# Outer product in two 64-row halves, one set of pair rows, two sets of field rows, and work spread over a body

## The chip, the cores and the metric

One core of one Trainium2 chip. The metric is the time of one execution on the device, in microseconds (us); the median of three runs before the change is 696.62 us (695.99 to 697.70).

## What is computed

A recommender tower for 512 examples. Of each example 39 embedding rows of 16 numbers are looked up in 39 tables (X0: 512 x 39 x 16). Three layers follow, each an interaction with X0 (a compressed interaction network), and every layer's output is summed over the 16 columns:

```
Xi = X0
for W, b in ((W0, b0), (W1, b1), (W2, b2)):       # 128 outputs each
    Xi = einsum('hjk,bjd,bkd->bhd', W.reshape(H, 39, Xi.shape[1]), X0, Xi) + b
    res.append(Xi.sum(axis=2))
```

The 384 sums and a dense context of 16 numbers go through a small network (400 to 512, 512 to 256, 256 to 1, with relu) to one number for each example.

## The kernel before, in words

**Groups.** 512 examples are 16 groups of 32 (NG, GB); a group is 512 columns (example, d), four tiles of 128 (TG). Each group is one "body" for every engine; bodies 1 to 12 run in a loop of two.

**Layer 0** (M in the order lists, line 422) uses the symmetry of the pairs: seven chunks of 117 rows, each the product of a row block `xa` and a shifted block `xb`, multiplied by GpSimd (line 658; in the prologue by VectorE) and accumulated by TensorE in `ps_x1`. ScalarE makes `x1_hi` (line 573), VectorE `x1_lo` (line 664) and the sum over d (line 667), ScalarE `x1f` (line 581). Chunk 0 of the next group may overwrite `ps_x1` only after `x1f`: line 421.

**Layer 1** has two parts. For 32 of the 39 fields, a slot L (lines 444 to 446) multiplies a tile of x1 with 512 columns of weights (four fields), in three matmuls of split precision, into one PSUM bank; 8 slots are a tile and 32 a group. What comes out must be scaled by the embedding of its field and added up into `acc`. KIND says who: of the kinds V, ScalarE scales the bank in place (line 596) and VectorE adds it (line 706); of the kinds D, VectorE multiplies and adds in four instructions (line 697). Then line 713 (R) folds four fields of `acc` into `x2`. For the other seven fields GpSimd multiplies `xr` (a field's row on all partitions) with `x1f` (line 810), TensorE multiplies it with the weights (B, line 430), and VectorE adds the result (F, line 721).

**Layer 2** only needs sums over d. So TensorE forms for each tile of eight examples the outer product of x2 and the embeddings (O, line 452): `x2` is 128 rows (example, d) by 128, and `embd` holds the embeddings on a block diagonal, 8 blocks of 40 columns, 320 in all. ScalarE copies it to `outer` (line 587). The weights of layer 2 are applied once for all groups in the tail (lines 526 to 537), and the last network follows.

**Embeddings.** GpSimd gathers rows (line 797); SP writes them to DRAM by field (`xt`, spread, lines 292 to 299), reads them back as `xa`, `xb` and `emb_t` (fetch, lines 301 to 310), as `xr` (repeat, line 315), and makes the diagonal of `embd` by eight transfers (line 321). TensorE transposes `emb_t` of 40 rows (E, line 410) and ScalarE copies it to `embs` (line 566).

**What sets the order.** Every engine's order in a body is a list sorted by due times in slots: `in_a_body`, `chain_order`, `pe_order`, `act_order`. A step due after slot 31 is done in the next body, for the group before. GpSimd's order is the string POOL_ORDER, SP's is written out. Slots, O, B and E each take one of seven PSUM banks `y` in turn (`BANKED`); N is an empty place that makes their number a multiple of seven. `bank_free` (line 383) waits for the reader of the bank's last use, and steps backward by seven places over an N.

```
M_AT, M_FIRST = [0.6 + 2 * c for c in range(NCH)], [14.6 + 2 * c for c in range(NCH)]
B_AT = [14, 18, 22, 26]
O_AT, O_ACT = [19.8, 23.8, 29.3, 37.3], [20.7, 24.7, 30.7, 38.7]
X1_ACT, X1_DVE, X1F_ACT = 14.6, 16, 16.6
```

In body 0 the M stand late (M_FIRST), with x1_hi, x1_lo and x1f at 28.6, 29.2 and 30.6. `xb` and `xa` have two sets, `xr` one. `repeat(g)` is the first thing in SP's body g, and waits until B of the group before is done.

## Time and profile before

| | |
|---|---|
| median of three runs | 696.62 us |
| the profiled execution | 695.85 us, its span 694.0 us, mean granted TensorE clock 0.995 |
| busy share of the span | TensorE 94%, weight loads 70%, VectorE 78%, ScalarE 71%, GpSimd 64% |
| transfers | 73.83 MB, 106 GB/s on average |

The span is from the first to the last instruction; the profiled execution is one of the program, and its time of 695.85 us holds 1.85 us around the span. Engines are PE (TensorE; PEld its weight loads), DVE (VectorE), ACT (ScalarE), POOL (GpSimd) and SP. A timeline row gives start and duration in us, engine, line and operation, and in brackets how long the engine was idle before it and what released it. TensorE's matmuls are pipelined and their ends are modelled, so distances between starts say what a matmul costs, durations don't. An fp32 matmul is two rows (two passes), a split-precision one is one row.

### The profile page before, as it was taken

To read this page: it belongs to the slowest core of one execution; us is meant where nothing else is said; L and a number is where in the kernel's file an instruction comes from. 1 tells how busy PE (TensorE), PEld (TensorE's weight loads), DVE (VectorE), ACT (ScalarE), POOL (GpSimd) and SP (SyncE) were. 2 spreads that over 40 slices of the span, in tenths; PEclk is the share of its full clock that TensorE was granted. 3 is DMA by queue.
4 is the path that set the end of the run, shared out by engine and by line. 5 is a ranking of instruction groups with operands and counts; after the bars stand their busy time and mean duration, and the time that the engine had idled before them with its cause. 6 is when DMAs were issued, how large, how long until landed. Compare 5 with 4: busy or idle time off the path is not lost.

```text
span 694.0 us, 13011 instructions
## 1 busy us (share of the span) xinstructions
PE 655.3 (94%) x3004; PEld 488.6 (70%) x3004; DVE 541.3 (78%) x1104; ACT 489.7 (71%) x1703; POOL 445.4 (64%) x410
## 2 busy tenths in 40 slices
PE   0388999999999999999999999999999999989998
PEld 0156678686878777777878686877777777867563
DVE  2565679888888888888889888888888888898641
ACT  0273677787777777787877787777777787887641
POOL 5788887776778676767778777767775624050320
PEclk9998999999999999999999999999999999999999
DMA  6664642636463353535362737364554633181000
GB/s 217 151 127 104 164 129 65 132 105 118 118 119 118 95 141 67 154 68 141 73 138 78 124 111 118 118 111 126 93 144 71 163 53 60 29 256 56 0 1 0
DMA packets 83100, 73.83 MB, mean 106 GB/s; under 512 B 49265, under 2 KB 52209, under 8 KB 82818
## 3 DMA queue, kind: packets, MB, share of 16 engines
q1 hardware_dynamic: 77954, 72.21, 43.6%
q0 software_dynamic: 5120, 1.32, 2.5%
q8 instruction: 10, 0.16, 0.1%
q14 instruction: 16, 0.13, 0.1%
HBM read 70.25 MB, written 1.94 MB: 104 GB/s over the span
## 4 chain that ended last, share of the span: by engine, by line
PE 87%; POOL 6%; issue 2%; DMA 2%; SPq 1%; DVE 1%; ACT 1%; POOLq 0%; DVEq 0%
PE y L444 16%; PE y L445 16%; PE y L446 16%; PE y L430 14%; PE ps_x L422 13%; PE y L452 5%; POOL rows L797 4%; DMA xr<-xt 2%; PE y L526 2%; POOL xr L810 1%; PE y L504 1%; PE y L547 1%; PE y L537 1%; PE y L535 1%; PE y L536 1%
## 5 line engine op out<-in xcount | busy, mean ns | idle before, releaser
L596 ACT ACTIVATE y<-y,embs 128x128 f32<-128x128 f32 x1536 | 421.9, 365 | 111.1 <-PE y L446 102.5
L706 DVE TENSOR_TENSOR acc<-y,acc 128x512 f32<-128x512 f32 x384 | 265.1, 690 | 52.2 <-ACT y L596 35.0
L444 PE MATMUL y<-w_hi,x_hi 128*128 128x512 f32 x512 | 270.5, 528 | 2.7 <-ACT embs L566 1.2
L810 POOL TENSOR_TENSOR xr<-xr,x1f 128x512 f32<-128x512 f32 x112 | 142.7, 1288 | 95.8 <-DMA xr<-xt 94.7
L445 PE MATMUL y<-w_lo,x_hi 128*128 128x512 f32 x512 | 201.3, 393 | 0.0
L446 PE MATMUL y<-w_hi,x_lo 128*128 128x512 f32 x512 | 201.2, 393 | 0.0
L797 POOL DMA_INDIRECT rows<-in_table,idx x160 | 156.3, 977 | 42.7 <-issue 27.2
L658 POOL TENSOR_TENSOR xb<-xb,xa 117x512 f32<-117x512 f32 x105 | 133.3, 1289 | 43.6 <-DMA xb<-xt 42.6
L422 PE MATMUL ps_x<-xb,w0s 117*128 117x512 f32 x224 | 116.9, 608 | 32.4 <-DVE xb L658 28.2
L444 PEld LDWEIGHTS y<-w_hi,x_hi 128*128 128x128 f32 x512 | 96.8, 189 | 48.1 <-issue 18.4
L430 PEld LDWEIGHTS y<-w1b,xr 128*128 128x128 f32 x896 | 120.0, 192 | 13.0 <-POOL xr L810 1.6
L445 PEld LDWEIGHTS y<-w_lo,x_hi 128*128 128x128 f32 x512 | 97.3, 190 | 39.8 <-issue 25.5
L430 PE MATMUL y<-w1b,xr 128*128 128x128 f32 x896 | 121.7, 276 | 1.2 <-POOL xr L810 1.2
L446 PEld LDWEIGHTS y<-w_hi,x_lo 128*128 128x128 f32 x512 | 96.4, 188 | 22.4
L422 PEld LDWEIGHTS ps_x<-xb,w0s 117*128 117x128 f32 x224 | 43.1, 194 | 46.0 <-issue 30.2
L697 DVE SCALAR_TENSOR_TENSOR acc<-y,embs,acc 128x128 f32<-128x128 f32 x256 | 72.1, 344 | 3.3
L713 DVE TENSOR_REDUCE x<-acc 128x128 f32<-128x512 f32 x64 | 68.2, 1066 | 6.0
L697 DVE SCALAR_TENSOR_TENSOR acc<-y,embs,b1z 128x128 f32<-128x128 f32 x256 | 71.5, 342 | 0.6 <-PE y L446 0.6
L452 PE MATMUL y<-embd,x 128*128 128x320 f32 x126 | 44.2, 433 | 0.0
L838 POOL TENSOR_TENSOR x_lo<-xb,x_hi 128x256 fp32r<-128x256 f32 x13 | 10.1, 779 | 40.1 <-ACT x_hi L642 40.1
L587 ACT COPY outer<-y 128x320 f32 (+1 forms) x64 | 30.0, 469 | 2.8 <-PE y L515 2.7
L775 DVE TENSOR_TENSOR w_lo<-outer,w_hi 128x512 fp32r<-128x512 f32 x26 | 19.4, 791 | 10.5 <-ACT w_hi L644 10.5
(64 smaller groups left out, 255.5 us busy)
## 6 DMA issues: line engine op xcount, KB each, us to landing
xr<-xt SPq DMA_DIRECT2D x112, 256.0 KB, 7.5
xb<-xt SPq DMA_DIRECT2D x112, 234.0 KB
xa<-xt SPq DMA_DIRECT2D x16, 234.0 KB
rows<-in_table,idx POOLq DMA_INDIRECT x160
xb<-in_w SPq DMA_DIRECT2D x1, 2496.0 KB, 15.5
outer<-in_w SPq DMA_DIRECT2D x1, 2048.0 KB, 10.6
embd<-embs SPq DMA_DIRECT2D x128, 10.0 KB
xt<-rows SPq DMA_DIRECT2D x80, 20.0 KB
```

What stands on the lines that cost most here:

```text
L422: nc.tensor.matmul(ps_x1[:, :], w0s[0:PP, c, :], xb[0:PP, par, c, :], start=(c == 0), stop=(c == NCH - 1)).then_inc(s_l0, 1)
L430: mm = nc.tensor.matmul(bank(("B", t, 0))[:, 0:H], xr[:, i, t * P:(t + 1) * P], w1b[:, i, :], start=(i == 0), stop=(i == NB - 1))
L444: nc.tensor.matmul(o, hi, w_hi[:, c], start=True, stop=False)
L445: nc.tensor.matmul(o, hi, w_lo[:, c], start=False, stop=False)
L446: nc.tensor.matmul(o, lo, w_hi[:, c], start=False, stop=True).then_inc(s_y, 1)
L452: nc.tensor.matmul(ps[:, 0:TB * NJ], x2[:, t, :], embd[:, par, t, :, :].rearrange("p b j -> p (b j)"), start=True, stop=True).then_inc(s_o ...
L596: last = nc.scalar.mul(ps[:, c], ps[:, c], embs[:, par, t, f + i:f + i + 1])
L658: return eng.tensor_tensor(xb[0:PP, par, c, :], xb[0:PP, par, c, :], xa[0:PP, par, :], ALU.mult)
L697: nc.vector.scalar_tensor_tensor(out=a[:, c], in0=ps[:, c], scalar=embs[:, par, t, f + i:f + i + 1], in1=b1z[:, min(i, 1), :] if prev is N ...
L706: nc.vector.tensor_tensor(a, ps[:, :], a, ALU.add).then_inc(s_chain, 1)
L797: nc.gpsimd.indirect_dma_start(out=rows[:, par, i, :], out_offset=None, in_=table, in_offset=bass.IndirectOffsetOnAxis(ap=idx[:, par, i:i ...
L810: nc.gpsimd.tensor_tensor(xr[:, i, :], xr[:, i, :], x1f[:, :], ALU.mult).then_inc(s_prodb, 1)
```

## The change

Five things are changed together.

1. **O in halves** (O and Q). Rows 0 to 63 and 64 to 127 of `x2` are two matmuls of 160 columns, into two neighbouring banks; `embd` has four blocks of 40 columns for each half. ScalarE's copy reads both banks at once.
2. **Buffers.** `xr` has two sets, fetched a body ahead; `xa` and `xb` have one set, and chunk c is fetched as soon as M of chunk c of the group before has read it. SP's order in a body is now spread, repeat for the next group, fetch, diagonal.
3. **Due times.** M stand 4.3 slots apart from 0.6 to 26.4, x1_hi, x1_lo and x1f at 28.2, 28.8 and 30.0, B at 14, 22, 30 and 38 (that of tile 3 in the next body), O at 19.8, 26.8, 35.8 and 43.8, E at 19.5 right ahead of O of tile 0. Four N are spread over the body; it has 49 bank places instead of 42. Body 0 keeps its late M, and the last body has its own list, in which B and O aren't late.
4. **KIND** is VVDVVVDV instead of DVVVDVVV; a V that comes first adds to a bias row of 512 columns.
5. **GpSimd's order** multiplies chunks 5 and 6 at the start of the next body, ahead of the fields.

TensorE's order in a middle body (a quote marks a step of the group before, B4 stands for four fields and B3 for three):

```
before: L0 M0 L1 L2 M1 L3 L4 M2 L5 O3' L6 M3 L7 L8 M4 L9 L10 M5 L11 L12 M6 L13 B4 L14 L15 B3 L16 L17 B4
        L18 L19 B3 O0 L20 L21 B4 L22 L23 B3 O1 L24 E L25 B4 L26 L27 B3 L28 L29 O2 L30 L31 N
after:  L0 M0 L1 L2 L3 O2' Q2' L4 M1 L5 B4' L6 L7 B3' N L8 L9 M2 L10 L11 O3' Q3' L12 L13 M3 B4 L14 L15 B3 N
        L16 L17 M4 L18 L19 E O0 Q0 L20 L21 B4 L22 M5 L23 B3 N L24 L25 L26 M6 O1 Q1 L27 L28 L29 B4 L30 L31 B3 N
```

The core of the diff:

```diff
-KIND = "DVVVDVVV"
+KIND = "VVDVVVDV"
 NV = KIND.count("V")
 YB = 7
-E_AT, E_ACT = 24.5, 24.5
-M_AT, M_FIRST = [0.6 + 2 * c for c in range(NCH)], [14.6 + 2 * c for c in range(NCH)]
-B_AT = [14, 18, 22, 26]
+TH = TB // 2
+LAG_V = 1.1
 B_PARTS = [(-0.3, range(0, 4)), (1.7, range(4, NB))]
-O_AT, O_ACT = [19.8, 23.8, 29.3, 37.3], [20.7, 24.7, 30.7, 38.7]
-X1_ACT, X1_DVE, X1F_ACT = 14.6, 16, 16.6
-X1_ACT_FIRST, X1_DVE_FIRST, X1F_ACT_FIRST = 28.6, 29.2, 30.6
-LAG_V = 1.1
-FIN_AT = [15, 19, 23, 27]
-def in_a_body(at):
-    return sorted((x % SG, x < SG, what) for x, what in at)
-def chain_order(x1_at):
-    at = [(x1_at, ("X", 0, 0))]
+MIDDLE = dict(m=[0.6 + 4.3 * c for c in range(NCH)], x1=(28.2, 28.8, 30.0), b=[14, 22, 30, 38],
+              f=[15, 23, 31, 39], o=[19.8, 26.8, 35.8, 43.8], e=19.5, n=[7.9, 15.9, 23.9, 31.9])
+FIRST = dict(MIDDLE, m=[14.6 + 2 * c for c in range(NCH)], x1=(28.6, 29.2, 30.6))
+LAST = dict(MIDDLE, b=[14, 18, 22, 26], f=[15, 19, 23, 27], o=[19.8, 24.8, 29.8, 40])
+O_ACT = 1.3
...
-POOL_ORDER = ("GG" + "FG" * 4 + "F" * 3 + "P" + "GP" * 4 + "PP")
-POOL_FIRST = ("F" * NB + "Q" * NCH + "G" * QF + "P" * NCH)
+POOL_ORDER = "ppFFFGFFGFFGPGPGPGPGPGGG"
+POOL_FIRST = "F" * NB + "Q" * NCH + "PGPGPGPGPG" + "G" * 5
...
-        xa = sb("xa", [P, 2, GC])
-        xb = sb("xb", [P, 2, NCH, GC])
-        xb_flat = xb[:, :, :, :].rearrange("p a c n -> p (a c n)")
-        xr = sb("xr", [P, NB, GC])
+        xa = sb("xa", [P, GC])
+        xbr = sb("xbr", [P, 3, NCH, GC])
+        xb = xbr[:, 0, :, :]
+        xr = [xbr[:, 1 + par, 0:NB, :] for par in range(2)]
...
-        embd = sb("embd", [P, 2, TG, TB, NJ])
+        embd = sb("embd", [P, 2, TG, TH, NJ])
...
+        def banks_of_outer(g, t, own):
+            if isinstance(g, int) and g == NG - 1 and own and t == TG - 1:
+                i, j = last_outer
+            else:
+                i, j = bank_number(g, ("O", t, 0), own), bank_number(g, ("Q", t, 0), own)
+            assert j == i + 1
+            return y_all[:, i:j + 1, 0:TH * NJ]
...
+                first = isinstance(g, int) and g == 0
+                if not first:
+                    if isinstance(g, int) and g == 1:
+                        sp.wait_ge(s_prod_first, NCH)
+                    else:
+                        sp.wait_ge(s_prod, count(g, NCH, -NCH))
+                    sp.sem_inc(s_sp_passed)
+                sp.dma_start(xa[0:PP, :], rows_at(19, 0)).then_inc(s_ab[0], 16)
                 for c in range(NCH):
-                    sp.dma_start(xb[0:PP, par, c, :], rows_at(XBASE[c], 1)).then_inc(s_ab[par][c], 16)
+                    if not first:
+                        sp.wait_ge(s_l0, count(g, NCH, c + 1 - NCH))
+                        sp.sem_inc(s_sp_passed)
+                    sp.dma_start(xb[0:PP, c, :], rows_at(XBASE[c], 1)).then_inc(s_ab[c], 16)
+                if not (isinstance(g, int) and g < 2):
+                    sp.wait_ge(s_unit, count(g, 1, -1))
+                    sp.sem_inc(s_sp_passed)
                 sp.dma_start(emb_t[0:NF, par, :],
...
-                    sp.dma_start(embd[p, par, :, b, :], embs[p, par, :, :]).then_inc(s_embd, 16)
+                    sp.dma_start(embd[p, par, :, b % TH, :], embs[p, par, :, :]).then_inc(s_embd, 16)
...
-                if not (isinstance(g, int) and g == 0):
-                    sp.wait_ge(s_yb, count(g, TG, 0))
-                    sp.sem_inc(s_sp_passed)
-                    repeat(g)
                 if there(g + 2):
                     sp.wait_ge(s_rows[par], loads(g, par, 16 * QF) + 16 * QF)
                     sp.sem_inc(s_sp_passed)
                     spread(g + 2, par)
+                if there(g + 1):
+                    if not (isinstance(g, int) and g == 0):
+                        sp.wait_ge(s_yb, count(g, TG, 0))
+                        sp.sem_inc(s_sp_passed)
+                    repeat(g + 1, 1 - par)
+                if there(g + 2):
                     sp.wait_ge(s_xt, count(g, 96, 3 * 96))
-                    sp.wait_ge(s_l0, count(g, NCH, NCH))
-                    sp.sem_inc(s_sp_passed)
-                    sp.wait_ge(s_unit, count(g, 1, 1))
                     sp.sem_inc(s_sp_passed)
                     fetch(g + 2, par)
                 if there(g + 1):
                     sp.wait_ge(s_embs, count(g, 1, 2))
+                    sp.wait_ge(s_embd, count(g, 16 * TB, 16 * TB))
...
-            def outer_product(g, par, t, ps):
-                pe.wait_ge(s_chain, chained(g, TILE_CHAIN[t][-1]))
-                if t == 0:
-                    pe.wait_ge(s_embd, count(g, 16 * TB, 16 * TB))
-                nc.tensor.matmul(ps[:, 0:TB * NJ], x2[:, t, :],
-                                 embd[:, par, t, :, :].rearrange("p b j -> p (b j)"),
-                                 start=True, stop=True).then_inc(s_outer, 1)
+            def outer_half(g, par, t, half, ps):
+                if half == 0:
+                    pe.wait_ge(s_chain, chained(g, tile_chain(g, t)[-1]))
+                    if t == 0:
+                        pe.wait_ge(s_embd, count(g, 16 * TB, 16 * TB))
+                p = slice(half * TH * D, (half + 1) * TH * D)
+                mm = nc.tensor.matmul(ps[:, 0:TH * NJ], x2[p, t, :],
+                                      embd[p, par, t, :, :].rearrange("p b j -> p (b j)"),
+                                      start=True, stop=True)
+                if half:
+                    mm.then_inc(s_outer, 1)
...
+                to = outer[:, :, bass.ds(n * TB, TB)].rearrange("p j (h b) -> p j h b", h=2)
+                nc.scalar.copy(to, ps.rearrange("p h (b j) -> p j h b", b=TH)).then_inc(s_outer_sb, 1)
...
+            def add(g, par, t, k, ps):
+                a = acc[:, t % 2, :]
+                prev = previous(g, ("V", t, k))
                 dve.wait_ge(s_scaled, count(g, TG * NV, SCALED_AT[t, k]))
-                after(g, previous(("V", t, k)))
-                nc.vector.tensor_tensor(a, ps[:, :], a, ALU.add).then_inc(s_chain, 1)
+                if prev is None:
+                    acc_free(g, t)
+                else:
+                    after(g, prev)
+                nc.vector.tensor_tensor(a, ps, b1z[:, :] if prev is None else a, ALU.add).then_inc(s_chain, 1)
...
+                    elif what == "p" and there(g + 1):
+                        pairs(g + 1, order.count("P") + i)
```

## Rows read from the trace of the kernel before

**Rows 1.** The page, part 4: the chain of work that ended last.

```profile
PE 87%; POOL 6%; issue 2%; DMA 2%; SPq 1%; DVE 1%; ACT 1%; POOLq 0%; DVEq 0%
```

**Rows 2.** Windows of group 6's body and group 15's; columns in the first line.

```profile
core 0: us, PE busy (x) PEld busy (x) DVE busy (x) ACT busy (x) POOL busy (x), PEclk, DMA share, GB/s
273.06:310.21 37.15, 37.15 (x179) 28.70 (x179) 31.44 (x67) 28.86 (x104) 27.81 (x25) 1.00 0.45 111
604.41:638.26 33.85, 32.09 (x161) 25.32 (x160) 30.27 (x65) 27.55 (x102) 9.00 (x7) 1.00 0.60 172
```

**Rows 3.** TensorE timeline, group 6's body: start, duration, line, count.

```profile
272.21 0.39 PE L444 MATMUL y<-w_hi,x_hi 128*128 128x512 f32 x1
...
272.89 1.02 PE L422 MATMUL ps_x<-xb,w0s 117*128 117x512 f32 x2
...
274.45 0.40 PE L444 MATMUL y<-w_hi,x_hi 128*128 128x512 f32 x1
...
276.69 0.70 PE L452 MATMUL y<-embd,x 128*128 128x320 f32 x2
...
277.93 1.02 PE L422 MATMUL ps_x<-xb,w0s 117*128 117x512 f32 x2
...
286.22 1.05 PE L430 MATMUL y<-w1b,xr 128*128 128x128 f32 x8
...
287.80 0.40 PE L444 MATMUL y<-w_hi,x_hi 128*128 128x512 f32 x1
...
299.36 0.40 PE L446 MATMUL y<-w_hi,x_lo 128*128 128x512 f32 x1
299.68 0.44 PE L410 MATMUL y<-ident,emb_t 40*128 40x40 f32 x4
...
300.86 1.05 PE L430 MATMUL y<-w1b,xr 128*128 128x128 f32 x8
```

**Rows 4.** TensorE timeline in the tail, around the 16-row product.

```profile
642.83 1.12 PE L504 MATMUL y<-ctx_sb,xb 16*128 16x512 f32 x2
643.79 1.02 PE L504 MATMUL ps_x<-ctx_sb,xb 16*128 16x512 f32 x2
644.65 1.02 PE L504 MATMUL y<-ctx_sb,xb 16*128 16x512 f32 x2
645.60 1.13 PE L526 MATMUL y<-outer,xb 128*128 128x512 f32 x2
646.56 1.02 PE L504 MATMUL y<-outer,xb 128*128 128x512 f32 x2
```

**Rows 5.** TensorE timeline, end of group 0's body; idle time and releaser in brackets.

```profile
78.19 0.39 PE L446 MATMUL y<-w_hi,x_lo 128*128 128x512 f32 x1
...
84.52 1.10 PE L422 MATMUL ps_x<-xb,w0s 117*128 117x512 f32 x2 [0.44 <-ACT x1f L581]
```

**Rows 6.** ScalarE timeline, end of group 0's body.

```profile
78.62 1.11 ACT L596 ACTIVATE y<-y,embs 128x128 f32<-128x128 f32 x4 [0.44 <-PE y L446]
79.63 0.71 ACT L573 ACTIVATE x_hi<-ps_x,bias 128x512 fp32r<-128x512 f32 x1
...
83.69 0.69 ACT L581 ACTIVATE x1f<-ps_x,bias 128x512 f32<-128x512 f32 x1 [0.65 <-DVE z L667]
84.27 0.42 ACT L587 COPY outer<-y 128x320 f32<-128x320 f32 x1
```

**Rows 7.** VectorE timeline, end of group 0's body.

```profile
79.28 0.29 DVE L721 TENSOR_TENSOR acc<-y,acc 128x128 f32<-128x128 f32 x1 [1.97 <-PE y L430]
...
81.27 1.13 DVE L697 SCALAR_TENSOR_TENSOR acc<-y,embs,acc 128x128 f32<-128x128 f32 x4
82.31 0.74 DVE L664 SCALAR_TENSOR_TENSOR x_lo<-ps_x,bias,x_hi 128x512 fp32r<-128x512 f32 x1
82.97 0.68 DVE L667 TENSOR_REDUCE z<-ps_x 128x32 f32<-128x512 f32 x1
```

**Rows 8.** The page, part 5: VectorE's add of a scaled slot.

```profile
L706 DVE TENSOR_TENSOR acc<-y,acc 128x512 f32<-128x512 f32 x384 | 265.1, 690 | 52.2 <-ACT y L596 35.0
```

More of the change, by code:

```diff
@@ L86 @@
-CHAINS, LATE = sum(done), done[0]
-TILE_CHAIN = [[w for _, _, w in sorted((not own, x, w) for x, own, w in CHAIN if w[0] != "X" and w[1] == t)]
-              for t in range(TG)]
-def chained(g, what, before=0):
-    n, alone, own = CHAIN_AT[what]
-    if isinstance(g, int) and own and g == 0:
-        return alone - before
-    if isinstance(g, int) and not own and g == NG - 1:
-        return NG * CHAINS - LATE + alone - before
-    return count(g, CHAINS, n - before - LATE + (0 if own else CHAINS))
@@ new lines, in act_order, with in_bodies, late, own @@
+def act_order(at):
+    steps = [(t * NS + k, ("V", t, k)) for t in range(TG) for k in range(NS) if KIND[k] == "V"]
+    steps += [(at["e"] + 0.5, ("E", 0, 0)), (at["x1"][0], ("X", 0, 0)), (at["x1"][2], ("Y", 0, 0))]
+    return steps + [(s + O_ACT, ("O", t, 0)) for t, s in enumerate(at["o"])]
+def in_bodies(order):
+    def late(at):
+        return [(x - SG, False, what) for x, what in order(at) if x >= SG]
+    def own(at):
+        return [(x, True, what) for x, what in order(at) if x < SG]
+    def sort(steps):
+        return [(mine, what) for x, mine, what in sorted(steps)]
+    return {"first": sort(own(FIRST) + late(MIDDLE)), "middle": sort(own(MIDDLE) + late(MIDDLE)),
+            "last": sort([(x, True, what) for x, what in order(LAST)] + late(MIDDLE))}
@@ new lines, in body_of, with there @@
+def body_of(g):
+    return {0: "first", NG - 1: "last"}.get(g, "middle") if isinstance(g, int) else "middle"
+def there(g):
+    return not isinstance(g, int) or 0 <= g < NG
+PE_ORDER, ACT_ORDER, CHAIN = in_bodies(pe_order), in_bodies(act_order), in_bodies(chain_order)
+BANKED = {kind: [(what, own) for own, what in steps if what[0] in "LOQEN" or what[0] == "B" and what[2] == 0]
+          for kind, steps in PE_ORDER.items()}
+assert all(len(BANKED[kind]) % YB == 0 for kind in ("first", "middle"))
@@ new lines, with late_in_body, bank_number, chain_counts @@
+assert [w for w, _ in BANKED["first"]] == [w for w, _ in BANKED["middle"]]
+def late_in_body(what):
+    return (what, False) in BANKED["middle"]
+def bank_number(g, what, own):
+    return BANKED[body_of(g)].index((what, own)) % YB
+def chain_counts(kind):
+    counts, n = {}, 0
+    for own, what in CHAIN[kind]:
+        if kind == "first" and not own:
+            continue
+        n += {"D": 4, "X": 0}.get(what[0], 1)
+        counts[own, what] = n
+    return counts, n
+CHAIN_AT = {kind: chain_counts(kind)[0] for kind in CHAIN}
@@ new lines, with tile_chain @@
+CHAINS = chain_counts("middle")[1]
+LATE = CHAINS - chain_counts("first")[1]
+def tile_chain(g, t):
+    own = [what for mine, what in CHAIN[body_of(g)] if mine and what[0] != "X" and what[1] == t]
+    after = [what for mine, what in CHAIN["middle"] if not mine and what[1] == t]
+    return own if body_of(g) == "last" else own + after
+def chained(g, what, before=0):
+    own = (True, what) in CHAIN_AT[body_of(g)]
+    body = g if own else g + 1
+    n = CHAIN_AT[body_of(body)][own, what] - before
+    return n if isinstance(body, int) and body == 0 else count(body, CHAINS, n - LATE)
@@ L456, in step @@
             def step(g, par, own, what):
                 kind, a, i = what
+                of, of_par = (g, par) if own else (g - 1, 1 - par)
+                if not there(of):
+                    return
                 if kind == "L":
                     bank_free(g, what)
-                    slot(g, par, a, bank(what)[:, :])
+                    slot(g, par, a, bank(g, what))
                 elif kind == "E" and there(g + 1):
                     bank_free(g, what)
-                    transposes(g + 1, 1 - par, bank(what))
+                    transposes(g + 1, 1 - par, bank(g, what))
@@ L600, in body @@
                 act.wait_ge(s_embs, count(g, 1, 1))
[L601 removed]
+                for own, (kind, a, k) in ACT_ORDER[body_of(g)]:
                     if kind == "V":
```

277 lines of the change are left out of this document (124 added, 153 removed).

## The prediction

> **What bounds the kernel now.** Read the chain of waits first [rows 1]: 87% of the span is TensorE, nearly all of it lines 444 to 452 and 422. The windows say where [rows 2]: in an unrolled body (group 6, 273.06 to 310.21 us) TensorE is busy 37.15 of 37.15 us, VectorE 31.44, ScalarE 28.86, GpSimd 27.81, at full clock. Busy alone doesn't make it the bound, so I price the body by distances between starts in the TensorE timeline [rows 3]. A slot's three matmuls (272.21 to 272.89) take 0.68; I use 0.685. A pair chunk M with a slot takes 1.56 (272.89 to 274.45), so M is 0.875. The outer product O with a slot takes 1.24 (276.69 to 277.93), O 0.555. Four fields of B with a slot take 1.58 (286.22 to 287.80), so 0.895, 0.224 a field or 0.112 a pass with its weight load; B of a tile (7 fields) is 1.57. The transposes E with a slot, after the last matmul before them, span 1.50 (299.36 to 300.86): less 0.685 and that matmul's 0.23, E is 0.585. Sum of a body: 32 slots 21.92, 7 M 6.12, 4 B 6.27, 4 O 2.22, E 0.585 = 37.12 of 37.15. So 14 middle bodies have nothing to gain from smoother buffers or better order. Only fewer TensorE microseconds help, and anything added to TensorE, or any wait of it, is paid 14 times.
>
> **The halves.** The same x2 and embd rows are used, 64 at a time; each half streams 160 columns instead of 320. All four passes (two for each fp32 half) can't cost more than one after the other, 0.555 as now, nor less than two halves wholly side by side, 0.27. Between them I take 0.45: the row nearest in form is B [rows 3], where a weight load and its pass follow each other every 0.112, and two halves have four loads, though only half the columns each. The load count is the part which halving doubles.
>
> **The change of shape.** A matmul with fewer rows stands twice in the trace among full ones. In the tail [rows 4] the 16-row product starts at 642.83, the next at 643.79: 0.96 where the pair behind it takes 0.86 (643.79 to 644.65). The way back costs 645.60 − 644.65 = 0.95 and then 0.96: 0.09 and 0.10 over 0.86, together 0.19. E (40 rows) starts 0.32 after the matmul before it instead of 0.23 [rows 3], again 0.09 late before its exposed load. So 0.19 a way, 0.38 for going and returning. For a part which isn't in 64-row form in this trace I bound this by 0 (64 rows count as the full form) and 0.46. I take 0.38 since both examples agree. The Trainium skill, "TensorEngine Tiling (Array Packing)", section Key Properties, says that changing the tiling mode drains the engine; by that rule the price is paid at each O that stands among full-height matmuls, and the trace's late starts agree.
>
> In a middle body the new order is O of tile 2 of the group before, O of tile 3, then E directly followed by O of tile 0, then O of tile 1. Three stand alone: 0.38 + 0.45 = 0.83 instead of 0.555, +0.275 each. One shares E's switch: 0.45 instead of 0.555, −0.105. Body: +0.72.
>
> **The pair chunks spread out.** M now runs from slot 0.6 to 26.4 instead of 12.6, so the layer-0 result is complete only five and a half slots before the next body's M0 overwrites it. The path is: ScalarE scale of slot 27, scale of slot 28, copy of O, x1_hi; VectorE x1_lo, sum; ScalarE x1f; M0 (line 421 waits for it). Today the body 0 has such a late order. From the last matmul of slot 27 (78.19 [rows 5]): the scale starts 0.43 later (78.62), the next step 1.01 after it (79.63) [rows 6]; a second scale 1.01; O's copy 0.42 (84.27); x1_hi its whole 0.71 (79.63), x1_lo to sum 0.66 (82.31 to 82.97), sum to x1f 0.72 (83.69), x1f to M0 0.83 (84.52) [rows 5 to 7]. Sum 5.79. Meanwhile TensorE has 0.23, slots 28 and 29 1.37, four fields 0.895, slots 30 and 31 1.37, three fields 0.67, slot 0 0.685 = 5.22. M0 waits 0.57; I take 0.55. The bounds are 0 (shorter copies, better overlap) and 0.9 (one more ScalarE queueing of about 0.3). x1_lo is ready at 4.3, slot 0 wants it at 4.5: no wait there. Behind M0 on TensorE stands the rest of the body, so it is paid in full.
>
> **Buffers and queues, costed at nothing.** Seven banks serve 49 places instead of 42 in a body (a second bank for O, four empty places instead of one). The nearest case is the second half of tile 2, which takes slot 31's bank: VectorE's steps from x1_lo (3.6 us after slot 27's last matmul, by the sum above) to that slot's add are x1_lo 0.66, sum 0.6, two adds at 0.69, four multiply-adds 1.13, fields 0.29, one add 0.69 [rows 7, 8]: 8.3 or 8.4. TensorE wants the bank after M0's start 5.8, M0 0.875, three slots 2.06 and the way into the first half, 0.3: 9.0. Thin but covered; were the cover gone, each 0.1 us is 1.4 us in all. One set of xb means that chunk c of group g+2 is fetched only after M of g+1 has read it, with a whole body before use; the field rows, now fetched a body ahead, no longer wait. GpSimd keeps its 24 steps and 27.81 busy of 37.15 [rows 2]. SP issues the same 30 transfers. diagonal(g+1) now stands behind the fetch of chunk 6, after slot 26.4, and is needed in the next body's slot 19.8. First adds to b1z are the same VectorE instruction.
>
> **Body 0 and the end.** Body 0 gives B of tile 3 (−1.57) and O of tile 2 (−0.555) to body 1, which hands its own on; one O shares E (−0.105), one stands alone (+0.275). The wait at its end falls from today's 1.45 (78.19 to 84.52 is 6.33; TensorE work in it, 0.23, three fields, five slots and one O, is 4.88) to 0.55: −0.90. Sum −2.86. The last body takes what moved: 21.92 + 5 B 7.85 + 5 O at 0.83 = 33.9 against 33.85 measured [rows 2], where early slots wait for VectorE today; those gaps now hold B. VectorE's 30.27 stays under it. +0.1, and the last O +0.3.
>
> **Sum.** 14 × (0.72 + 0.55) = 17.8; −2.9; +0.4: +15.3 on the profiled 695.85 = 711.2. The median 696.62 lies 0.8 above that execution. I say 711.0, for shares of the wait that may be covered. My ends for this case: 0.27 for the halves gives a body +0.0, with the wait 0.55: about 701; 0.555, a switch of 0.46 and a wait of 0.9: about 722.
>
> **Rivals.**
> *Halves side by side at no switching cost: faster.* The order E, O would then hide nothing either; O costs 0.27, body −1.14 + 0.55 = −0.59, times 14 = −8.3. Body 0: −2.12 − 0.57 − 0.90 = −3.6. The last body drops to VectorE's pace, about −1.5, the last O −0.3: total −13.7, 683. Against it: the late starts in rows 3 and 4. For it: no 64-row half is in this trace, and E's 0.585 also holds its four loads. The Trainium skill, "TensorE: Matmul & The Clock Gate", section The mechanism, states that matmuls on different row groups overlap with starts some 4 ns apart; by that rule the stream term is the 0.27 end. No row here has two row groups at once. Chance 0.15.
> *Side by side, switch paid, M0's wait covered.* Halves 0.27, body 0.0, body 0 −2.12 − 0.19 − 1.45 = −3.8: 693. Needs two good ends. Chance 0.12. With part of the wait left it lies within 0.3% of no change, 0.06.
> *The forecast.* Chance 0.55.
> *A serial ring of transfers: slower still.* M6 at slot 26.4 releases chunk 6, the fetch lands, GpSimd multiplies chunk 6 and only then its seven field products, of which four are due at slot 13.7. GpSimd idles 9.3 us a body [rows 2], so this decides only if fetch and queueing take over some 9 us more than counted. A miss of 2 us is 28 in all, on top of the forecast: 739. Chance 0.12.
> That the change does nothing isn't separate: it would need the halves at 0.555, no switch and no wait.
>
> **Numbers.** A measurement of this kernel can't tell apart less than about 0.3%, 2.1 us. Faster 0.27, same 0.06, slower 0.67. The range reaches to 684 (leaving out below it part of the first rival) and 722 (leaving out the ring): 0.07 and 0.12 outside. The slower cases alone: 701 to 722.
>
> **What will show it.** Middle bodies 38.4 us apart. O with a slot among full matmuls about 1.5 instead of 1.24; E to the end of O shorter than their present sum. M0's row with an idle of about 0.5 released by x1f, line 421. The wait of GpSimd for xr gone, that for xb perhaps larger, without a TensorE wait behind it. Body 0 about 2.8 shorter, the last about equal. The forecast is wrong if O with a slot takes under 1.24, or if TensorE waits for GpSimd in middle bodies.

## The result, and the profile after

| | before | after |
|---|---|---|
| median | 697.16 us (4 runs, 695.99 to 698.41) | 723.25 us (4 runs, 721.69 to 726.44) |
| ratio | | 1.038, 95% interval 1.034 to 1.042 |
| the profiled execution | 695.85, span 694.0 | 726.44, span 724.6, mean clock 0.981 |

The change makes the kernel 3.8% slower. The forecast was slower by 2% (711.0, range 684 to 722), so the sign is right and the size isn't: the median lies above the range. The page of the kernel after, parts 1 and 4 and two groups of part 5:

```profile
PE 672.3 (93%) x3132; PEld 483.1 (67%) x3132; DVE 540.1 (75%) x1104; ACT 488.6 (67%) x1703; POOL 443.9 (61%) x410
...
PE 48%; POOL 29%; issue 15%; ACT 4%; DVE 3%; DMA 0%; POOLq 0%; DVEq 0%; ACTq 0%; SPq 0%
...
L721 POOL TENSOR_TENSOR xbr<-xbr,xa 117x512 f32<-117x512 f32 x105 | 134.4, 1290 | 127.0 <-DMA xbr<-xt 125.7
...
L522 PE MATMUL y_all<-embd,x 64*128 64x160 f32 x256 | 36.0, 347 | 0.4 <-DMA embd<-embs 0.4
```

The chain was 87% TensorE and is now 48% TensorE and 29% GpSimd [rows 1]. That is a sign that somewhere GpSimd's work ends last, though it is busy only 61% of the span. Where, the windows tell: one body each of group 1 and group 7, from its first M to the next, and the last body, group 15's, which has no M, from about the place where one would stand to the tail.

```profile
core 0: us, PE busy (x) PEld busy (x) DVE busy (x) ACT busy (x) POOL busy (x), PEclk, DMA share, GB/s
82.86:137.24 54.38, 46.27 (x186) 32.95 (x187) 28.27 (x60) 27.02 (x96) 41.26 (x39) 0.82 0.46 91
327.46:365.40 37.94, 37.61 (x187) 27.99 (x187) 31.52 (x67) 28.78 (x105) 27.26 (x25) 1.00 0.48 109
631.00:666.07 35.07, 34.31 (x183) 26.07 (x183) 30.77 (x67) 27.69 (x101) 8.68 (x7) 1.00 0.30 113
```

A body of the middle takes 37.94 instead of 37.15 [rows 2], which is +0.79 where +1.27 was forecast. One body, that of group 1, takes 54.38, and its clock is 0.82. The whole difference of the spans, 30.6 us, falls into pieces between the first M of each body (84.52 before [rows 5], 82.86 after):

| | before | after | difference |
|---|---|---|---|
| up to the first M of group 1 | 84.52 | 82.86 | −1.7 |
| body of group 1 | 37.46 | 54.38 | +16.9 |
| bodies of groups 2 to 13 | 445.98 | 455.84 | +9.9 |
| bodies of groups 14 and 15 | 70.30 | 72.99 | +2.7 |
| tail | 55.7 | 58.5 | +2.8 |

The tail's part belongs in the main to the profiled execution: its matmuls show rows of 1.9 to 2.1 us where others show 1.02 for some 7 us, at the lower clock level. That execution is also 3.2 us above the median.

**Inside a middle body.** TensorE's timeline of the kernel after:

```profile
301.40 0.39 PE L514 MATMUL y_all<-w_hi,x_lo 128*128 128x512 f32 x1
...
302.19 0.50 PE L512 MATMUL y_all<-w_hi,x_hi 128*128 128x512 f32 x1
...
303.68 1.02 PE L492 MATMUL ps_x<-xbr,w0s 117*128 117x512 f32 x2
...
311.26 0.39 PE L514 MATMUL y_all<-w_hi,x_lo 128*128 128x512 f32 x1
311.58 0.37 PE L480 MATMUL y_all<-ident,emb_t 40*128 40x40 f32 x3
...
313.81 1.05 PE L498 MATMUL y_all<-w1b,xbr 128*128 128x128 f32 x8
...
326.71 0.40 PE L514 MATMUL y_all<-w_hi,x_lo 128*128 128x512 f32 x1
327.46 1.10 PE L492 MATMUL ps_x<-xbr,w0s 117*128 117x512 f32 x2 [0.35 <-ACT x1f L645]
```

O alone (left out, at 301.71): from the last matmul before it (301.40) to the M behind two slots (303.68) is 2.28; less that matmul's 0.23 and two slots of 0.685, O takes 0.68 instead of 0.555. With the forecast's 0.38 for the change of shape, the halves themselves take 0.295, almost the side-by-side end of 0.27. That is a difference and no row of its own; experiment 12 measures the halves without the 0.38. E with O: the matmul before E starts at 311.26, so to 313.81 it is 2.55, less 0.23 and 1.37, 0.95; before it was 0.585 + 0.555 = 1.14. M0: from 326.71 to 327.46 is 0.75, less 0.23, 0.52 of waiting, released by x1f. Body: 3 × 0.12 − 0.19 + 0.52 = +0.69 of the measured 0.79. The remaining 0.1 isn't in a row of its own; experiment 3 below takes it away together with the wait.

**The body of group 1.** GpSimd's timeline, kernel after:

```profile
53.52 8.71 POOL L721 TENSOR_TENSOR xbr<-xbr,xa 117x512 f32<-117x512 f32 x7
81.54 1.27 POOL L721 TENSOR_TENSOR xbr<-xbr,xa 117x512 f32<-117x512 f32 x1 [19.32 <-DMA xbr<-xt]
...
103.63 3.70 POOL L871 TENSOR_TENSOR xbr<-xbr,x1f 128x512 f32<-128x512 f32 x3
```

and the same place in the kernel before:

```profile
62.80 0.98 POOL L797 DMA_INDIRECT rows<-in_table,idx  x1 [0.81 <-POOL idx L793]
...
75.03 8.70 POOL L658 TENSOR_TENSOR xb<-xb,xa 117x512 f32<-117x512 f32 x7
...
86.95 1.29 POOL L810 TENSOR_TENSOR xr<-xr,x1f 128x512 f32<-128x512 f32 x1
```

Before, ten gathers (62.80 to 75.02) filled the time in which the pair rows of group 2 came in, and their products began without a wait. After, POOL_FIRST puts the first pair product ahead of the gathers: GpSimd stands idle for 19.32 us, and gathers, the last products and the field products all follow 16.7 us late (86.95 to 103.63). SP's part in it, kernel after:

```profile
64.77 5.41 SPq L382 DMA_DIRECT2D xbr<-xt  x7
70.39 1.46 SPq L366 DMA_DIRECT2D xa<-xt  x1
71.96 9.14 SPq L372 DMA_DIRECT2D xbr<-xt  x7
```

The seven transfers of group 1's field rows are now issued ahead of the pair rows. Chunk 0 is issued at 71.96 (68.05 before), and the product that waits for it starts 9.6 us later (81.54), while the DMA engines' share is 1.01 (70 to 78 us) and 0.83 (78 to 86). TensorE meets the late field products in the middle of the body:

```profile
104.95 0.49 PE L498 MATMUL y_all<-w1b,xbr 128*128 128x128 f32 x2 [3.76 <-POOL xbr L871]
...
110.64 0.80 PE L498 MATMUL y_all<-w1b,xbr 128*128 128x128 f32 x2 [2.46 <-POOL xbr L871]
```

Two shorter waits stand between these (0.73 and 0.42) and one behind them (0.42, at 115.52): 7.8 us in all. Much of the rest is the clock: behind them, from 110 to 120 us, the granted clock is 0.53, near the lower level of 1.2 GHz, and from 82.86 to 95 it is 0.76, right behind a wait of 3.21 at M0. At those clocks 10 and 12.14 us hold 5.3 and 9.2 us of full-speed work: 7.6 us lost. With the 0.8 that every body pays, 16.2 of the 16.9 us are accounted for.

### The profile page after: what moved, and what is told of

The parts are those of the page before. It is cut to its first block, busy times and chain, and to the rows that moved or that the text cites. A ratio compares the mean times of both kernels' runs of the same rounds, so it can differ in the third digit from the quotient of the medians.

```text
span 724.6 us, 13452 instructions
## 1 busy us (share of the span) xinstructions
PE 672.3 (93%) x3132; PEld 483.1 (67%) x3132; DVE 540.1 (75%) x1104; ACT 488.6 (67%) x1703; POOL 443.9 (61%) x410
## 4 chain that ended last, share of the span: by engine, by line
PE 48%; POOL 29%; issue 15%; ACT 4%; DVE 3%; DMA 0%; POOLq 0%; DVEq 0%; ACTq 0%; SPq 0%
POOL rows L858 12%; PE y_all L512 9%; POOL xbr L871 8%; POOL xbr L721 8%; PE y_all L514 8%; PE y_all L513 8%; PE ps_x L492 7%; PE y_all L498 6%; PE y_all L522 2%; ACT y_all L660 2%; PE y_all L570 2%; PE y_all L590 2%; DVE acc L775 1%; PE y_all L611 1%; DVE z L730 1%
## 5 line engine op out<-in xcount | busy, mean ns | idle before, releaser
L660 ACT ACTIVATE y_all<-y_all,embs 128x128 f32<-128x128 f32 x1536 | 418.2, 356 | 161.8 <-PE y_all L514 161.6
L775 DVE TENSOR_TENSOR acc<-y_all,acc 128x512 f32<-128x512 f32 x320 | 220.9, 690 | 66.4 <-ACT y_all L660 57.1
L512 PE MATMUL y_all<-w_hi,x_hi 128*128 128x512 f32 x512 | 252.8, 494 | 4.1 <-ACT embs L630 1.2
L721 POOL TENSOR_TENSOR xbr<-xbr,xa 117x512 f32<-117x512 f32 x105 | 134.4, 1290 | 127.0 <-DMA xbr<-xt 125.7
L514 PE MATMUL y_all<-w_hi,x_lo 128*128 128x512 f32 x512 | 202.9, 396 | 0.0
L513 PE MATMUL y_all<-w_lo,x_hi 128*128 128x512 f32 x512 | 202.4, 395 | 0.0
L871 POOL TENSOR_TENSOR xbr<-xbr,x1f 128x512 f32<-128x512 f32 x112 | 140.7, 1284 | 31.1 <-ACT x1f L645 30.6
L762 DVE SCALAR_TENSOR_TENSOR acc<-y_all,embs,acc 128x128 f32<-128x128 f32 x512 | 144.2, 344 | 19.7 <-PE y_all L514 13.6
L498 PEld LDWEIGHTS y_all<-w1b,xbr 128*128 128x128 f32 x896 | 121.2, 192 | 26.6 <-POOL xbr L871 10.7
L498 PE MATMUL y_all<-w1b,xbr 128*128 128x128 f32 x896 | 124.1, 278 | 7.9 <-POOL xbr L871 7.8
```

The costliest lines, as they stand in the source:

```text
L498: mm = nc.tensor.matmul(ps[:, 0:H], xr[par][:, i, t * P:(t + 1) * P], w1b[:, i, :], start=(i == 0), stop=(i == NB - 1))
L512: nc.tensor.matmul(o, hi, w_hi[:, c], start=True, stop=False)
L513: nc.tensor.matmul(o, hi, w_lo[:, c], start=False, stop=False)
L514: nc.tensor.matmul(o, lo, w_hi[:, c], start=False, stop=True).then_inc(s_y, 1)
L660: last = nc.scalar.mul(ps[:, c], ps[:, c], embs[:, par, t, f + i:f + i + 1])
L721: return eng.tensor_tensor(xb[0:PP, c, :], xb[0:PP, c, :], xa[0:PP, :], ALU.mult)
```

## The experiments

All against the kernel before on the same chip. Ratios carry their 95% interval. Distances are between first M's of neighbouring bodies.

**1. gathers_first**: the changed kernel with GpSimd's first body in another order.

```diff
-POOL_FIRST = "F" * NB + "Q" * NCH + "PGPGPGPGPG" + "G" * 5
+POOL_FIRST = "F" * NB + "Q" * NCH + "G" * QF + "P" * 5
```

> The changed kernel, but GpSimd's order in body 0 does its ten gathers ahead of the five pair products. Start theory: most of the excess over the forecast is one chain at the start. GpSimd waits 19.3 us for the pair rows of group 2 with the gathers queued behind that wait, so the field products of group 1 start at 103.6 us and TensorE stands for them in body 1. With the gathers inside the wait, field products start at about 91, body 1 (M0 to M0) falls from 54.4 to about 39, the time from 723.3 to about 708. Rival (the middle bodies carry the excess): body 1 is only a symptom, middle bodies stay at 37.95 and the time falls by less than 5 us.

Measured: 714.02 us, ratio 1.023 (1.019 to 1.027). Group 1's body falls from 54.4 to 39.6, though it starts 1.7 later (84.52). So the order of GpSimd's first body costs some 9 us in all. The body doesn't win all it could: GpSimd still waits 6.66 for chunk 0, and three middle bodies are now 38.9 to 39.0 instead of 37.95, with waits of 0.7 us for field products.

**2. x1_early**: M 4 slots apart instead of 4.3, and layer 0's results taken two slots earlier.

```diff
-MIDDLE = dict(m=[0.6 + 4.3 * c for c in range(NCH)], x1=(28.2, 28.8, 30.0),
+MIDDLE = dict(m=[0.6 + 4 * c for c in range(NCH)], x1=(26.2, 26.8, 28.0),
```

> The changed kernel, but in bodies 1 to 15 the seven M stand 4 slots apart instead of 4.3, and x1_hi, x1_lo and x1f are due two slots earlier. If M0 waits for x1f alone (0.5 us at each body's start), the wait goes and a middle body falls from 37.95 to about 37.45, 7 us in all (716). Rival: another reader stands close behind (a PSUM bank, VectorE's chain) and the body stays above 37.8.

Measured: 724.83, ratio 1.039 (1.036 to 1.043). M0's wait is gone, but the body is 38.04 to 38.09, not 37.45: the wait has moved, as the rival had it. First TensorE's timeline, then ScalarE's:

```profile
172.74 0.50 PE L512 MATMUL y_all<-w_hi,x_hi 128*128 128x512 f32 x1 [0.46 <-ACT outer L652]
```

```profile
171.69 0.69 ACT L645 ACTIVATE x1f<-ps_x,bias 128x512 f32<-128x512 f32 x1 [0.19 <-DVE z L730]
172.27 0.42 ACT L652 COPY outer<-y_all 128x320 f32 x1
```

The slot at 172.74 wants the bank of O of tile 1; its copy stands behind x1f on ScalarE.

**3. x1f_behind_o**: the same, with x1f 0.2 of a slot later, behind that copy.

```diff
-x1=(28.2, 28.8, 30.0)
+x1=(26.2, 26.8, 28.2)
```

> x1_early, but x1f is due 0.2 slots later, so that ScalarE's copy of the outer product of tile 1 stands ahead of it. In x1_early M0's wait for x1f was gone and slot 31 waited 0.46 us for that copy, which stood behind x1f. If these two are all that stood in the way, both waits go and a middle body falls from 38.05 to about 37.5, the time to about 716. Rival: the next reader takes their place and the body stays above 37.9.

Measured: 717.77, ratio 1.028 (1.026 to 1.030), bodies of 37.30 to 37.32. Both waits are gone, and 37.94 − 37.31 = 0.63 with them. The total gains 5.5 and not 14 × 0.63 = 8.8: three bodies take 37.9 to 38.0, and the first M of group 1 is 1.2 us later (84.03). What is left over the 37.15 of before, 0.16, is the outer products: 3 × 0.12 − 0.19 = 0.17. The middle body is thereby accounted for.

**4. same_rows**: both halves read rows 0 to 63, so nothing can run on two row groups. The kernel leaves out rows 64 to 127 of `x2` and `embd`; the number and size of its matmuls are the same.

```diff
-                p = slice(half * TH * D, (half + 1) * TH * D)
+                p = slice(0, TH * D)
```

> The changed kernel, but both halves of the outer product read rows 0 to 63 of x2 and of embd, so the second half of each eight examples is computed from the wrong rows. Everything else is the same: two matmuls of 160 columns, two banks, one change of shape. If the halves owe their short time to running side by side on two row groups, this makes them run one after the other: an O standing alone rises from 0.675 to about 0.93 us, the middle body by 4 x 0.25 to about 38.95, the time by about 15 us (738). Rival: the passes were short because of half the columns alone, and nothing changes (below 0.05 an O).

Measured: 740.07, ratio 1.060 (1.056 to 1.063), bodies 39.01: +1.07, 0.265 for each O. In its timeline of TensorE, an O (left out between these rows) is as much longer:

```profile
257.64 0.39 PE L514 MATMUL y_all<-w_hi,x_lo 128*128 128x512 f32 x1
...
258.70 0.50 PE L512 MATMUL y_all<-w_hi,x_hi 128*128 128x512 f32 x1
```

From 257.64 to 258.70 is 1.06, against 0.79 (301.40 to 302.19) with the halves on different rows: a difference of 0.27, one half's two passes. So the halves do run side by side. The Trainium skill, "TensorE: Matmul & The Clock Gate", section The mechanism, says that matmuls on different row groups overlap and start some 4 ns apart. The trace agrees: the first matmuls of the two halves start 6 ns apart (301.715 and 301.721), and both halves take 0.295 against 0.56 when they share rows.

**5. whole_o**: O in one matmul of 128 rows by 320 columns again, all else of the change kept.

```diff
-        embd = sb("embd", [P, 2, TG, TH, NJ])
+        embd = sb("embd", [P, 2, TG, TB, NJ])
...
+                nc.tensor.matmul(ps[:, 0:TB * NJ], x2[:, t, :],
+                                 embd[:, par, t, :, :].rearrange("p b j -> p (b j)"),
+                                 start=True, stop=True).then_inc(s_outer, 1)
```

> The changed kernel with the outer product whole again: one matmul of 128 rows and 320 columns into one bank (the bank of the second half stays empty), a diagonal of eight blocks, and no change of shape. From the distances between starts: three lone O fall from 0.675 to 0.555, E with O of tile 0 rises from 0.95 to 1.14. Body 37.95 becomes about 37.8, the time about 2.5 us less (721). Rival (the forecast's terms, 0.83 for a lone O and 0.45 beside E): body down 0.7, the time by 11 us to 712.

Measured: 724.38, ratio 1.038 (1.035 to 1.040). Most bodies are 37.74, 0.20 less than with halves; some are 38.1 to 39.0 with waits for GpSimd, and group 1's is 54.3 as before. The total doesn't tell the two forms of O apart: what the body wins is lost to bodies in which GpSimd is late.

**6. e_apart**: the transposes one slot later, so that they don't stand next to an O.

```diff
-e=19.5
+e=20.6
```

> The changed kernel, but the transposes E stand one slot behind the outer product of tile 0 instead of right ahead of it, so TensorE goes to few-row form and back five times in a body instead of four. If a change of shape costs about 0.19 us each way, a middle body rises by 0.3 to 0.38 (37.95 to about 38.3) and the time by about 5 us (728). Rival: there is no such price, E and O each cost their own matmuls, and the body stays within 0.05 of 37.95.

Measured: 729.44, ratio 1.044 (1.042 to 1.048), bodies 38.27, +0.33 for one more change of shape there and back. The Trainium skill, "TensorEngine Tiling (Array Packing)", section Key Properties, says that a change of the tiling mode drains the engine; in this case the price is 0.33 here and 0.38 by rows 4.

**7. repeat_early**: group 1's field rows are issued in the prologue, behind the fetch of group 1, and no more in body 0.

```diff
-                    repeat(g + 1, 1 - par)
+                    if not (isinstance(g, int) and g == 0):
+                        repeat(g + 1, 1 - par)
...
             fetch(1, 1)
+            repeat(1, 1)
```

> The changed kernel, but the field rows of group 1 (seven transfers of 256 KB) are issued once in the prologue, behind the fetch of group 1, instead of in SP's body 0 ahead of the pair rows of group 2. GpSimd's order stays as changed. Start theory, in its cause: GpSimd's 19.3 us wait for the pair rows comes from their place behind those seven transfers on SP (5.4 us of issue) and in the transfer engines. Then the wait falls to about 10 us, field products of group 1 start near 94 instead of 103.6, body 1 falls from 54.4 by about 9 to 45, the time to about 714. Rival: the wait is set by the products of group 1 (62.2 us), before which the row buffer isn't free, and by the fetch alone; then the wait stays above 16 us and the time above 720.

Measured: 721.80, ratio 1.035 (1.033 to 1.037). GpSimd still waits 17.90 us for chunk 0. The seven transfers now delay what stands behind them earlier on: diagonal(0), for which the first O waits 10.3 us, then the writing of group 2's rows (71.5), then the fetch (75.9 instead of 70.4). Taking them out of body 0 didn't take them off SP's path. The rival's numbers came (a wait above 16, a time above 720), but its cause didn't: group 1's products are done at 62 to 63 us, and the fetch is held up by SP's own queue.

**8. fetch_first**: in body 0 the pair rows of group 2 are fetched ahead of the field rows of group 1.

```diff
-                if there(g + 1):
-                    if not (isinstance(g, int) and g == 0):
-                        sp.wait_ge(s_yb, count(g, TG, 0))
-                        sp.sem_inc(s_sp_passed)
+                if there(g + 1) and not (isinstance(g, int) and g == 0):
+                    sp.wait_ge(s_yb, count(g, TG, 0))
+                    sp.sem_inc(s_sp_passed)
                     repeat(g + 1, 1 - par)
...
                     fetch(g + 2, par)
+                if isinstance(g, int) and g == 0:
+                    repeat(1, 1)
```

> Only the order on SP in body 0: the seven transfers of group 1's field rows are issued behind the fetch of group 2's pair chunks instead of ahead of them. Theory (the first product of body 0 waits 19.3 us for chunk 0 since the chunk stands behind seven long field transfers in SP's order and in the DMA queues): the wait falls to 6 to 11, body 1 from 54.4 to 40 to 44, total 708 to 713. Rival (the DMA engines' bandwidth is what is short: from 78 to 86 us they were 90 to 100% busy, and both sets of rows have to come): the chunks land earlier, but the field rows, now last, make the field products and so the late steps of body 1 wait instead; body 1 stays at 50 or more, total 719 to 724.

Measured: 714.97, ratio 1.025 (1.022 to 1.029). GpSimd's wait halves:

```profile
73.13 1.28 POOL L721 TENSOR_TENSOR xbr<-xbr,xa 117x512 f32<-117x512 f32 x1 [9.84 <-DMA xbr<-xt]
```

but group 1's body takes 47.7, where the theory wanted 40 to 44. The field products start at 95.26 instead of 103.63, still 8 us later than before, as long as the gathers stand behind that wait. The total is 8.3 us better and sits between the two expectations: putting right the order of SP or of GpSimd alone gives 8 to 9 us, and the two overlap (experiment 10). The share of 90 to 100% that the expectation gives for the DMA engines holds from 70 to 78 us (1.01); from 78 to 86 it is 0.83.

**9. both_fixes**: experiments 1 and 3 together, so ten gathers go ahead and x1f is at 28.2.

> Both repairs on the changed kernel at once: GpSimd's first body with the seven gathers ahead of the five pair products, and x1f six tenths of a slot behind the second outer product's copy. Theory (the loss has two independent parts, the ring of the first bodies and 0.65 us of x1f wait in each body): gathers_first gave 714.0, and x1f_behind_o took 0.65 from each of 14 bodies, so 714.0 - 9.1 = 705, between 704 and 707; bodies at 37.3, body 1 between 38 and 40. Rival (the two meet: with the pair chunks due earlier GpSimd, which in gathers_first made TensorE wait in three middle bodies, gets later still): those waits grow, several bodies above 38, 709 to 713. Neither gets below the kernel before (697), since each body keeps +0.17 and the first bodies some 5.

Measured: 705.69, ratio 1.014 (1.011 to 1.017). That is 17.6 below the changed kernel, 9.2 of gathers_first and 14 × 0.63 less a little, as the theory had it, and something of the rival is there as well: bodies alternate between 37.3 and 37.7 to 38.8, 37.85 on average, with waits of 0.1 to 0.9 in a body for field products.

**10. all_fixes**: 1, 3 and 8 together.

> All three repairs on the changed kernel: GpSimd's gathers first and SP's pair-chunk fetch first in body 0, and x1f behind the second outer product's copy. Theory (the loss at the start is the order of transfers and products in body 0, and once it is gone only the halves' +0.17 a body is left): body 1 37.3 to 38, the rest 37.3 with at most the GpSimd waits of both_fixes (7 us in all over 13 bodies), total 702 to 704. Rival (both_fixes already has bodies that wait by turns for GpSimd's field products, 37.85 on average, since gather, spread, fetch and product form a ring longer than a body: what is won in body 1 is given back later): body 1 is shorter but the distance from body 1's first M to body 14's stays or grows, total 705 to 708. Neither reaches the kernel before (697).

Measured: 705.15, ratio 1.012 (1.010 to 1.014). The rival holds. Group 1's body is 37.37, as short as a body can be here, and group 2's is 41.37, of which 3.2 are waits for field products (the two shown and one of 0.72). TensorE's timeline, then GpSimd's:

```profile
134.47 0.49 PE L498 MATMUL y_all<-w1b,xbr 128*128 128x128 f32 x2 [0.95 <-POOL xbr L871]
138.14 0.49 PE L498 MATMUL y_all<-w1b,xbr 128*128 128x128 f32 x2 [1.57 <-POOL xbr L871]
```

```profile
110.18 1.28 POOL L721 TENSOR_TENSOR xbr<-xbr,xa 117x512 f32<-117x512 f32 x1 [13.08 <-DMA xbr<-xt]
...
147.24 1.29 POOL L721 TENSOR_TENSOR xbr<-xbr,xa 117x512 f32<-117x512 f32 x1 [6.80 <-DMA xbr<-xt]
```

From group 1's first M to group 14's it is 491.6 us, against 492.1 in both_fixes. What body 1 won, body 2 gave back, and the total is only 0.5 below both_fixes: with GpSimd's order put right, SP's adds almost nothing. The 7.9 us that remain over the kernel before are, in the two profiled executions, −4.5 up to the first M of group 1, +8.1 in the thirteen bodies to group 14's first M and +4.3 behind it. The way once round, in the same kernel's timelines of GpSimd and SP: first pair product 110.18; six more gathers behind the first, the last at 123.96; group 4's rows written from 126.60; field rows from 130.59; `xa` at 136.25, the chunks from 137.60; the first pair product waits for them until 147.24. That is 37.06 us for one round, each step behind the one before, in a body of 37.3. A late start is made up by 0.2 us a body at most. That this ring sets the bodies of 37.7 and more fits the numbers and wasn't tried by shortening it; why they alternate stays open.

**11. paired**: the changed kernel with 1, 3 and 7, and O of two tiles together with one change of shape, four bank places in a row.

```diff
-              f=[15, 23, 31, 39], o=[19.8, 26.8, 35.8, 43.8], e=19.5, n=[7.9, 15.9, 23.9, 31.9])
+              f=[15, 19, 29, 37], o=[20.8, 20.83, 42.8, 42.83], e=20.7, n=[10.9, 16.9, 23.9, 31.9])
```

> Everything the runs point to: the gathers ahead of the pair products in body 0, the field rows of group 1 in the prologue, x1f early and behind the copy, and the halved outer products two at a time: E with O of tiles 0 and 1, and O of tiles 2 and 3 together in the next body, two changes of shape and back in a body instead of four. With 0.295 for a halved O and 0.38 for going and returning, body 21.92 + 6.12 + 6.27 + 0.585 + 0.59 + 0.97 = 36.45 against 37.15 in the kernel before; 14 bodies give 10 us, start and end may cost 3: 691, about 1% faster than before. Rival: four bank places in a row make TensorE wait for readers, the body stays at 37.2 or more, and the kernel is no faster than before.

Measured: 758.24, ratio 1.087 (1.085 to 1.089), bodies of 40.3 to 40.4. TensorE's waits in one body:

```profile
265.94 0.50 PE L514 MATMUL y_all<-w_hi,x_hi 128*128 128x512 f32 x1 [1.34 <-DVE acc L777]
...
269.62 0.50 PE L514 MATMUL y_all<-w_hi,x_hi 128*128 128x512 f32 x1 [0.70 <-ACT outer L654]
283.58 0.50 PE L514 MATMUL y_all<-w_hi,x_hi 128*128 128x512 f32 x1 [0.73 <-ACT embs L632]
```

With one of 0.20 between them nearly 3 us a body, all for banks. In this order seven banks don't carry four places in a row beside slots that take one each. B and the empty places moved too, so how much is due to the four places alone isn't shown.

**12. pairs_in_before**: the kernel before, with two tiles' O together; both upper halves go to one bank and both lower halves to the next, so a pair takes two banks.

```diff
-O_AT, O_ACT = [19.8, 23.8, 29.3, 37.3], [20.7, 24.7, 30.7, 38.7]
+O_AT, O_ACT = [23.8, 37.3], [24.7, 24.71, 38.7, 38.71]
...
+                for n, t in enumerate((2 * pair, 2 * pair + 1)):
+                    for h in range(2):
+                        p = slice(h * 64, (h + 1) * 64)
+                        mm = nc.tensor.matmul(y_all[:, i + h, n * 160:(n + 1) * 160], x2[p, t, :],
+                                              embd[p, par, t, 4 * h:4 * h + 4, :].rearrange("p b j -> p (b j)"),
+                                              start=True, stop=True)
```

The transposes move to right ahead of the first pair, and the empty place N to slot 4.9.

> The kernel before with nothing but its outer products changed: two tiles together, each in two 64-row halves, both tiles' upper halves in one bank and both lower halves in the next, so that a pair takes two banks and one change of shape there and back; the first pair directly behind the transposes, the second alone. Buffers, queues and the pair chunks are those of before. Theory (halves stream side by side, 0.295 for two of 160 columns against 0.555, and a change of shape costs 0.38 there and back): E with two O is 0.585 + 0.19 + ... as measured 0.95 for E with one O and 0.295 for another, 1.24, against 1.695 before, and the second pair 0.38 + 0.59 = 0.97 against 1.11, so the body is 37.15 - 0.455 - 0.14 = 36.55 and the total 697.2 - 14 x 0.6 = 689, between 688 and 691. Rival (banks: a pair holds two banks until both copies of ScalarE are through, and three bank places stand in a row there, as in paired, where TensorE waited up to 1.3 a body): waits of 0.3 to 1.5 a body for bank copies or adds, bodies 36.9 to 38, total 694 to 709.

Measured: 691.66 (5 runs, 690.31 to 692.37), ratio 0.992 (0.990 to 0.993): 0.8% below the kernel before. The bodies from group 2's on are 36.54 to 36.55, as computed. The second pair, and two waits at the end, in TensorE's timeline:

```profile
307.44 0.39 PE L448 MATMUL y_all<-w_hi,x_lo 128*128 128x512 f32 x1
307.76 0.81 PE L457 MATMUL y_all<-embd,x 64*128 64x160 f32 x8
308.51 0.50 PE L446 MATMUL y_all<-w_hi,x_hi 128*128 128x512 f32 x1
...
599.45 0.81 PE L457 MATMUL y_all<-embd,x 64*128 64x160 f32 x8 [1.89 <-DVE acc L717]
...
630.10 2.04 PE L512 MATMUL y_all<-z,xb 128*128 128x512 f32 x2 [3.27 <-DVE acc L717]
```

From 307.44 to 308.51 is 1.07 for two tiles, where one tile's two halves took 0.79: another 0.28. This is two halves with no change of shape in it, and it leaves 0.68 − 0.28 = 0.40 for the change there and back. The total is 2.7 above the computed 689. In the profiled executions the thirteen bodies from the first M of group 1 gain 7.7; what follows them takes 131.05 instead of 126.05. There, in the last body, no M stand between the slots, and TensorE waits for VectorE's adds ahead of the pair (1.89) and of the tail's first product (3.27, the last two rows), behind which the granted clock is 0.85 up to 650 us. Up to the first M of group 1 it is 2.8 shorter, and that isn't the outer products' doing: the kernel before lost that much there to its clock (0.51 from 54.33 to 60.00, behind a wait of 3.67 at an M), and this one, with a wait of 1.37, didn't.

## Why the prediction was wrong, step by step

- **What bounds the kernel.** Right for the middle bodies, where TensorE's microseconds and M0's wait give the distance. (The chain's lines 444 to 452 and 422 leave out B, line 430, 14% of the span on the page; the sum has it.) It didn't look at what group 1's body would be bound by.
- **"The halves", 0.45: mis-sized.** Measured 0.28 (pairs_in_before), or 0.295 if the change of shape is put at 0.38. The choice went by the number of weight loads in B; same_rows shows that the halves lie on top of each other, and their loads add almost nothing. The end of 0.27 was nearly right.
- **"The change of shape", 0.38 there and back: right.** The lone O less the halves of pairs_in_before gives 0.40, e_apart gives 0.33 for one more.
- **"The pair chunks spread out", M0's wait 0.55: right.** 0.52, released by x1f, and x1f_behind_o gives back 0.63 a body.
- **The middle body** is therefore +0.79 instead of +1.27: over the twelve bodies of groups 2 to 13 the forecast was 5.4 us too high.
- **"Buffers and queues, costed at nothing": the step that failed.** For the middle bodies of this kernel it held. For body 0 it didn't: the sentences counted GpSimd's steps and SP's transfers ("keeps its 24 steps", "the same 30 transfers") and not their order. In body 0 a pair product was put ahead of the gathers, and seven field transfers ahead of the chunks that it waits for. Group 1's body is 16.9 us longer, of which 0.8 are every body's, 7.8 are TensorE's waits and about as much a clock that fell behind them. Alone, gathers_first gives back 9.2 us of the total and fetch_first 8.3. Together they overlap: with the x1f step gathers_first gives 17.6, and with fetch_first added 18.1.
- **"Body 0 and the end", −2.86 and +0.4:** body 0's end is 1.66 earlier instead of 2.9, since M0 of group 1 itself waits for the late chunk (3.21, line 721) and not for x1f. Even the 1.66 isn't the forecast's doing: the kernel before lost 2.8 us of that body to a clock of 0.51 behind a wait of 3.67, which the forecast didn't count, and the kernel after, with a wait of 1.08 there, ran it at 0.98. The last two bodies are +2.7. The miss is in the last one: from its first slot (629.74) to the tail it takes 36.33 where the sum had 33.9, though its work by these rows (32 slots, five B, five O at 0.68) is only 33.2. Two waits for VectorE, 0.46 and 0.22, show in the timeline; where the rest of the 3.2 goes stays open.
- **The rivals.** The serial ring was priced at 2 us in every body and given 0.12. Late products of GpSimd did decide, but once, at the start, and by the order in body 0 and not by M6's late release of chunk 6, which was the rival's reason. With the start mended, bodies of 37.7 and more fit a ring of transfers, at half a microsecond and not at 2.
- **The range.** Its slower side was built from terms of the middle body alone, times 14, and a loss that is paid once had no place in it. It was also added up wrongly: halves of 0.555, a switch of 0.46 and a wait of 0.9 make a body 3 × 0.46 + 0.9 = 2.28 longer, 31.9 in 14 bodies, less 2.2 for body 0, plus 0.4: 30.1 on 695.85, about 726 and not 722. With that end 723.25 would have lain in the range, by luck: none of these terms measured near its end (0.28, 0.40, 0.52), and the excess is somewhere else.

Put together, measured less forecast: −5.4 for groups 2 to 13, 16.9 − 1.3 = +15.6 for group 1's body, +1.2 for body 0, 2.7 − 1.4 = +1.3 for the last two bodies. That is +12.7 on 711.0, 723.7, against 723.25 measured; the profiled execution's own tail isn't in this.

## What to carry to other kernels

When a change reorders transfers or an in-order engine's steps, walk the first body by itself, event by event, with the landing time of each transfer: a step that waits must not be put ahead of steps that fill its wait. A stall of TensorE costs about twice its length where the clock falls behind it, as here in group 1's body; it doesn't always fall. And in this kernel halved outer products saved time only where they shared their change of shape with others, as beside the transposes and in a pair: alone, two halves lose 0.12 us against one whole matmul, together they win 0.6 us a body.

## What the hardware showed

- Two fp32 matmuls of 64 rows by 160 columns on different halves of the array take 0.28 to 0.295 us together (pairs_in_before, the lone O), 0.56 on the same half (same_rows). A whole O, with half as many weight loads, takes 0.555, so the loads add nothing that shows.
- A change between 64-row and full-height matmuls costs 0.33 to 0.40 us there and back. From the 40-row transposes to 64 rows it is 0.07 at most: E with O takes 0.95, against 0.585 for E and 0.295 for the halves.
- From the issue of chunk 0 to the start of the product that waited for it was 9.6 us while the field rows' transfers were under way, with a transfer issued each 0.8 to 1.3 us.
- Behind waits of 3.8 and 2.5 us TensorE's granted clock was 0.53 over ten microseconds, and behind one of 3.2 us 0.76 over twelve. In both_fixes a wait of 3.1 us at the same M0 left it at 1.00, so the length of one wait alone doesn't tell.
